# A two-layer graph attention kernel: other first loads, dense score matmuls, layer 2's attention scores by TensorE

## The edit

The first loads come in another order, with W1's transpose and W1 each cut into two halves over two queues, and att2 no longer broadcast. The matmuls that give W1's scores repeat their two columns 64 times; their results lie in the banks of `ps_z1` and `ps_pT`, and source and target columns now alternate. Two fillers follow them. ScalarE makes `bias1`. PE transposes W2 in step 1, ScalarE copies the transposes to SBUF, and PE makes layer 2's scores in step 2; DVE copies them in step 3. The fillers of the steps go from 3, 3, 3, 3 to 2, 0, 0, 2.

```diff
--- before.py
+++ after.py
@@ -29,7 +29,7 @@
     F, H, _ = att1_cols.shape
     HF = H * F
     DO = W2.shape[1]
-    WARM = 9
+    WARM = 8
     assert N == P and F == P and D % P == 0 and DO == D
     KC = D // P
     assert KC == 2
@@ -67,8 +67,10 @@
         bias2 = sb("bias2", [P, W2C])
         att1 = sb("att1", [P, H, 2])
         b1_all = sb("b1_all", [P, HG, HH * F])
-        att2_all = sb("att2_all", [P, 3, DO])
-        prod2 = sb("prod2", [P, 2, H, DO])
+        att2_rows = sb("att2_rows", [2 * KC, P])
+        att2_cols = sb("att2_cols", [P, 2, KC])
+        b2_all = sb("b2_all", [P, DO])
+        w2T = sb("w2T", [P, KC, H, P])
         ones = sb("ones", [P, P])
         ones_r = sb("ones_r", [P, P], F32R)
         ident = sb("ident", [P, P])
@@ -117,20 +119,31 @@
 
         ps_z2 = psum("ps_z2", [P, 512])
         ps_xl = psum("ps_xl", [P, HG, 512])
-        ps_z1 = psum("ps_z1", [P, H, P])
-        ps_pT = psum("ps_pT", [P, H, P])
+        ps_zp = psum("ps_zp", [P, KC, H, P])
+        ps_z1 = ps_zp[:, 0]
+        ps_pT = ps_zp[:, 1]
         ps_u = psum("ps_u", [P, H, P])
         ps_xl2 = psum("ps_xl2", [P, 512])
         ps_l2 = psum("ps_l2", [P, 512])
         ps_p2T = ps_l2[:, 0:P]
         ps_u2 = ps_l2[:, 0:DO]
-        ps_w1_scores = ps_l2[:, 0:KC * NS].rearrange("p (c j n) -> p c j n", c=KC, j=HG)
+        ps_w1_scores = ps_zp[:, :, :, 0:2].rearrange("p c (j h) s -> p (c j) h s", j=HG)
 
 
         w1_in = sem("w1_in")
+        w1_first_in = sem("w1_first_in")
         w1T_in = sem("w1T_in")
         b1_in = sem("b1_in")
         w2_in = sem("w2_in")
+        att2_in = sem("att2_in")
+        att2_made = sem("att2_made")
+        att2_done = sem("att2_done")
+        b2_in = sem("b2_in")
+        bias1_cleared = sem("bias1_cleared")
+        bias1_ready = sem("bias1_ready")
+        w2T_made = sem("w2T_made")
+        w2T_done = sem("w2T_done")
+        w2_scores_made = sem("w2_scores_made")
         consts_ready = sem("consts_ready")
         w1_hi_ready = sem("w1_hi_ready")
         w1_hi_first_ready = sem("w1_hi_first_ready")
...
@@ -193,6 +205,9 @@
         def live(g):
             return 0 <= g < B
 
+        def w1_score_columns(w):
+            return w[:, :, :, HH * F:GW].rearrange("p c j (h s) -> p (c j) h s", s=2)
+
         block = ctx.enter_context(nc.Block())
 
         @block.sync
@@ -227,8 +242,9 @@
                 if (t - STORE) % PAIR == PAIR - 1 and live(t - STORE):
                     store((t - STORE) // PAIR)
 
-            sp.dma_start(w1T[:].rearrange("p h c k -> p (h c k)"), W1T).then_inc(w1T_in, 16)
+            sp.dma_start(w1T[:, 0:HH].rearrange("p h c k -> p (h c k)"), W1T[:, 0:HH * D]).then_inc(w1T_in, 16)
             load_xT(0)
+            sp.dma_start(w1[:, 0].rearrange("p j n -> p (j n)"), W1[0:P]).then_inc(w1_first_in, 16)
             load_adj(0)
             sp.dma_start(w2[:, :, 0:DO], W2.rearrange("(h p) n -> p h n", p=P)).then_inc(w2_in, 16)
             load_xT(1)
...
@@ -332,7 +348,7 @@
                 act.wait_ge(xl_done, g + 1)
                 act.wait_ge(z1_made, g + 1)
                 for h in range(H):
-                    target = HH * F + HH + h % HH
+                    target = HH * F + 2 * (h % HH) + 1
                     last = nc.scalar.activation(lrelu1[:, g % 3, h], ps_z1[:, h, :], ACT.Prelu,
                                                 bias=xl[:, g % LR, h // HH, target:target + 1], alpha=NEG_SLOPE)
                 last.then_inc(lrelu1_done, 1)
@@ -390,42 +406,45 @@
                 if live(t - 7):
                     leaky2(t - 7)
                 if t == 0:
-                    act.wait_ge(w2_in, 16 * 2)
+                    act.wait_ge(w2_in, 16)
                     nc.scalar.copy(w2_hi[:, :, 0:DO], w2[:, :, 0:DO]).then_inc(w2_hi_ready, 1)
+                if t == 1:
+                    act.wait_ge(att2_made, 1)
+                    nc.scalar.copy(att2_cols[:], ps_xl2[:, 0:2 * KC].rearrange("p (s c) -> p s c", s=2)).then_inc(att2_done, 1)
+                    for c in range(KC):
+                        act.wait_ge(w2T_made, c + 1)
+                        nc.scalar.copy(w2T[:, c], (ps_pT, ps_u)[c][:, :, :]).then_inc(w2T_done, 1)
                 if t == 4:
-                    act.wait_ge(w2_scores_ready, 2 * H)
+                    act.wait_ge(w2_scores_ready, 1)
                     nc.scalar.copy(w2_hi[:, :, DO:W2C], w2[:, :, DO:W2C]).then_inc(w2_hi_ready, 1)
 
             act.dma_start(att1[:], att1_cols).then_inc(w1T_in, 16)
-            act.dma_start(w1[:].rearrange("p c j n -> p c (j n)"), W1.rearrange("(c p) n -> p c n", p=P)).then_inc(w1_in, 16)
+            act.dma_start(w1T[:, HH:H].rearrange("p h c k -> p (h c k)"), W1T[:, HH * D:H * D]).then_inc(w1T_in, 16)
+            act.dma_start(w1[:, KC - 1].rearrange("p j n -> p (j n)"), W1[P:D]).then_inc(w1_in, 16)
             act.dma_start(b1_all[:].rearrange("p j n -> p (j n)"), b1.partition_broadcast(P)).then_inc(b1_in, 16)
-            act.dma_start(att2_all[:].rearrange("p v n -> p (v n)"),
-                          att2_b2.partition_broadcast(P)).then_inc(w2_in, 16)
+            act.dma_start(att2_rows[:], att2_b2[0:2 * D].rearrange("(k p) -> k p", p=P)).then_inc(att2_in, 16)
+            act.dma_start(b2_all[:], att2_b2[2 * D:3 * D].partition_broadcast(P)).then_inc(b2_in, 16)
             act.wait_ge(consts_ready, 6)
 
             nc.scalar.activation(table_loaded[:], minus_one[:], ACT.Prelu, alpha=NEG_SLOPE)
-            act.wait_ge(w1_in, 16)
+            act.wait_ge(w1_first_in, 16)
             nc.scalar.copy(w1_hi[:, 0, :, 0:HH * F], w1[:, 0]).then_inc(w1_hi_first_ready, 1)
+            act.wait_ge(b1_in, 16)
+            act.wait_ge(bias1_cleared, 1)
+            nc.scalar.activation(bias1[:, :, 0:HH * F], b1_all[:], ACT.Identity, bias=ones[:, 0:1]).then_inc(bias1_ready, 1)
             for t in range(FIRST, STEPS):
                 step(t)
 
         @block.vector
         def _(dve):
-            done = [0]
-
-            def settle(last):
-                done[0] += 1
-                last.then_inc(setup_step, 1)
-                dve.wait_ge(setup_step, done[0])
-
-            def layer2_scores(h):
-                for s in range(2):
-                    nc.vector.tensor_tensor_reduce(prod2[:, s, h], w2[:, h, 0:DO], att2_all[:, s], 1.0, 0.0, ALU.mult, ALU.add,
-                                                   w2[:, h, DO + s:DO + s + 1]).then_inc(w2_scores_ready, 1)
+            def layer2_scores():
+                dve.wait_ge(w2_scores_made, 1)
+                nc.vector.tensor_copy(w2[:, :, DO:W2C], ps_xl2[:, 0:2 * H].rearrange("p (h s) -> p h s", h=H)).then_inc(w2_scores_ready, 1)
 
             def layer2_bias():
+                dve.wait_ge(b2_in, 16)
                 dve.wait_ge(colsum_made, 1)
-                nc.vector.tensor_tensor(bias2[:, 0:DO], att2_all[:, 2], ps_z2[:, 0:DO], ALU.subtract).then_inc(bias2_ready, 1)
+                nc.vector.tensor_tensor(bias2[:, 0:DO], b2_all[:], ps_z2[:, 0:DO], ALU.subtract).then_inc(bias2_ready, 1)
                 nc.vector.tensor_scalar(bias2[:, DO:W2C], ps_z2[:, DO:W2C], -1.0, None, ALU.mult).then_inc(bias2_ready, 1)
                 dve.wait_ge(bias2_ready, 2)
 
@@ -438,6 +457,8 @@
                 nc.vector.tensor_tensor(xl2[:, g % 3], ps_xl2[:, 0:W2C], bias2[:], ALU.add).then_inc(xl2_done, 1)
 
             def xl_out(g):
+                if g == 0:
+                    dve.wait_ge(bias1_ready, 1)
                 nc.vector.tensor_tensor(xl[:, g % LR], ps_xl[:, :, 0:GW], bias1[:], ALU.add).then_inc(xl_done, 1)
 
             def moments_begin(g):
@@ -459,7 +480,7 @@
                                                ALU.is_le, ALU.mult).then_inc(mask_done, 1)
 
             def mask_scores1(g):
-                source = ps_xl[:, :, HH * F:HH * F + HH].unsqueeze(3).broadcast_to([P, HG, HH, P])
+                source = ps_xl[:, :, HH * F:GW:2].unsqueeze(3).broadcast_to([P, HG, HH, P])
                 every_head = mask[:, g % MR].unsqueeze(1).unsqueeze(1).broadcast_to([P, HG, HH, P])
                 dve.wait_ge(mask_done, g + 1)
                 dve.wait_ge(xl_made, g + 1)
@@ -516,10 +537,8 @@
                     layer_norm(t - 12)
                 if live(t - 1):
                     xl_out(t - 1)
-                if t == 1:
-                    dve.wait_ge(w2_in, 16 * 2)
-                if 1 <= t < 1 + H:
-                    layer2_scores(t - 1)
+                if t == 3:
+                    layer2_scores()
                 if live(t - 8):
                     max2(t - 8)
                 if live(t - 3):
@@ -543,19 +562,17 @@
 
             dve.wait_ge(consts_ready, 6)
             nc.vector.tensor_copy(ones_r[:], ones[:])
-            settle(nc.vector.memset(bias1[:], 0.0))
+            nc.vector.memset(bias1[:], 0.0).then_inc(bias1_cleared, 1)
             dve.wait_ge(w1_in, 16)
             nc.vector.tensor_copy(w1_hi[:, KC - 1, :, 0:HH * F], w1[:, KC - 1]).then_inc(w1_hi_ready, 1)
```

(51 more changed lines are left out.)

## The computation

```python
def gat_layer(x, mask, W, a_src, a_dst, bias, concat):
    xl = (x @ W).reshape(B, N, H, F)
    asrc = jnp.einsum('bnhf,hf->bnh', xl, a_src)
    adst = jnp.einsum('bnhf,hf->bnh', xl, a_dst)
    e = jax.nn.leaky_relu(asrc[:, :, None, :] + adst[:, None, :, :], NEG_SLOPE)
    e = jnp.where(mask[..., None], e, NEG_INF)
    attn = jax.nn.softmax(e, axis=1)
    out = jnp.einsum('bsdh,bshf->bdhf', attn, xl)
    out = out.reshape(B, N, H * F) if concat else out.mean(axis=2)
    return out + bias
mask = (adj > 0) | jnp.eye(N, dtype=bool)[None]
h = jax.nn.elu(gat_layer(x, mask, W1, att_src1, att_dst1, b1, concat=True))
h = gat_layer(h, mask, W2, att_src2, att_dst2, b2, concat=False)
out = _layernorm(x + h, axis=-1)
```

## The kernel as it stood

| | before |
|---|---|
| time, median of 3 runs (lowest, highest) | 371.46 us (370.16, 371.72) |
| profiled execution, its own time | 371.37 us |
| its span | 369.6 us |
| PE busy | 357.2 us (97%) |
| ACT busy | 330.2 us (89%) |
| DVE busy | 318.7 us (86%) |
| POOL busy | 306.5 us (83%) |
| w1T from issue to landing (issued at 0.79 us) | 3.9 us |
| W1 from issue to landing (issued at 1.22 us) | 5.6 us |
| W2 from issue to landing (issued at 2.16 us) | 7.8 us |
| att2 and b2, broadcast, from issue to landing (issued at 2.23 us) | 8.7 us |
| PE busy from 60 to 340 us | 280.0 of 280.0 us |
| PE busy from 25 to 30 us | 3.09 of 5.00 us |

### Its profile

One profiled execution on the slowest core, in us unless ns is written; L12 is line 12 of the kernel. 1 busy time (PEld: TensorE's weight loads), 2 busy tenths in 40 slices (PEclk: granted clock), 3 DMA queues, 4 the chain that ended last, 5 costly groups with the idle time before them and its releaser, 6 DMA issues.

```text
span 369.6 us, 9296 instructions
## 1 busy us (share of the span) xinstructions
PE 357.2 (97%) x2882; PEld 349.8 (95%) x2882; DVE 318.7 (86%) x890; ACT 330.2 (89%) x1221; POOL 306.5 (83%) x623
## 2 busy tenths in 40 slices
PE   8979999999999999999999999999999999999982
PEld 8969999999999999999999999999999999999871
DVE  2986778988898999888999899899998988998885
ACT  2388999999999999999999999999999999999961
POOL 2859889888898899889899988988898888876961
PEclk9999999999999999999999999999999999999997
DMA  7631212233221332322123332312332211111112
GB/s 262 223 114 47 80 49 74 99 102 101 72 62 69 103 101 99 101 90 80 53 83 101 102 99 101 84 61 71 91 99 101 72 59 59 29 59 37 51 59 85
DMA packets 19856, 32.19 MB, mean 87 GB/s; under 512 B 2272, under 2 KB 6880, under 8 KB 19808
## 3 DMA queue, kind: packets, MB, share of 16 engines
q1 hardware_dynamic: 19104, 30.42, 25.7%
q10 hardware_dynamic: 704, 1.18, 0.9%
HBM read 23.20 MB, written 8.39 MB: 85 GB/s over the span
## 4 chain that ended last, share of the span: by engine, by line
PE 92%; DVE 4%; issue 1%; POOL 1%; ACT 1%; POOLq 0%; DVEq 0%
PE ps_xl L611 24%; PE ps_xl L586 24%; PE ps_u L636 15%; PE ps_pT L580 7%; PE ps_l L607 7%; PE ps_z L649 7%; PE ps_l L643 2%; PE ps_z L657 2%; PE ps_z L574 1%; PE ps_l L691 1%; DVE prod L423 1%; DVE masked L466 1%; DVE xl L441 0%; DVE resid L505 0%; POOL attn L263 0%
## 5 line engine op out<-in xcount | busy, mean ns | idle before, releaser
L277 POOL TENSOR_TENSOR hT_lo<-hT,hT_hi 128x256 fp32r<-128x256 f32 x128 | 94.2, 756 | 30.3 <-ACT hT_hi L347 29.8
L342 ACT ACTIVATE prob<-lrelu,negmax 128x128 f32<-128x128 f32 x256 | 103.1, 418 | 0.5 <-DVE negmax L482 0.5
L263 POOL TENSOR_SCALAR attn<-prob,rden 128x128 f32<-128x128 f32 x256 | 90.7, 372 | 6.1 <-DVE rden L498 4.1
L336 ACT ACTIVATE lrelu<-ps_z,xl 128x128 f32<-128x128 f32 x256 | 73.8, 380 | 3.7 <-PE ps_z L649 3.7
L636 PE MATMUL ps_u<-attn1T,xl 128*128 128x128 f32 x512 | 67.8, 275 | 0.1
L636 PEld LDWEIGHTS ps_u<-attn1T,xl 128*128 128x128 f32 x512 | 62.2, 192 | 0.4 <-DVE hT L477 0.4
L505 DVE SCALAR_TENSOR_TENSOR resid<-ps_l,rden,x_sb 128x256 f32<-128x256 f32 x64 | 31.0, 484 | 31.6 <-PE ps_l L607 31.4
L342 ACT ACTIVATION_READ_ACCUMULATOR prob<-lrelu,negmax 128x1 f32 x256 | 54.4, 213 | 0.0
L611 PE MATMUL ps_xl<-w_hi,hT_hi 128*128 128x258 f32 x256 | 53.2, 330 | 0.0
L251 POOL TENSOR_TENSOR xT_lo<-xT_sb,xT_hi 128x256 fp32r<-128x256 f32 x64 | 47.0, 734 | 3.4 <-DVE w_lo L555 3.1
L466 DVE TENSOR_TENSOR masked<-ps_xl,mask 128x512 f32<-128x512 f32 x64 | 42.4, 662 | 4.2 <-PE ps_xl L586 4.0
(11 more groups left out here) (67 smaller groups left out, 833.1 us busy)
## 6 DMA issues: line engine op xcount, KB each, us to landing
xT_sb<-in_xT_dram SPq DMA_DIRECT2D x32, 256.0 KB, 2.8
x_sb<-in_x_dram SPq DMA_DIRECT2D x32, 256.0 KB, 2.8
out_dram<-y_sb SPq DMA_DIRECT2D x32, 256.0 KB, 2.1
adj_sb<-in_adj_dram SPq DMA_DIRECT2D x32, 128.0 KB, 2.1
w1T<-in_W1T_dram SPq DMA_DIRECT2D x1, 512.0 KB, 3.9
w<-in_W_dram ACTq DMA_DIRECT2D x1, 512.0 KB, 5.6
w<-in_W_dram SPq DMA_DIRECT2D x1, 512.0 KB, 7.8
att_all<-in_att_b_dram ACTq DMA_DIRECT2D x1, 384.0 KB, 8.7
```

The costliest lines, as they stand in the source:

```text
L263: last = nc.gpsimd.tensor_scalar(attn1[:, g % 3, h], prob1[:, g % 2, h], rden1[:, g % 3, h:h + 1], 1.0, ALU.mult, ALU.mult)
L277: nc.gpsimd.tensor_tensor(hT_lo[:, g % 2, heads], hT[:, g % 2, heads], hT_hi[:, g % 2, heads].bitcast(F32), ALU.subtract).then_inc(h_lo_do ...
L336: last = nc.scalar.activation(lrelu1[:, g % 3, h], ps_z1[:, h, :], ACT.Prelu, bias=xl[:, g % LR, h // HH, target:target + 1], alpha=NEG_SLOPE)
L342: return nc.scalar.activation(prob1[:, b, h], lrelu1[:, g % 3, h], ACT.Exp, bias=negmax1[:, b, h:h + 1], accum_out=den1[:, b, h:h + 1])
```

## Timing with the edit

Run time stayed within half a per cent, down by 0.3%.

The changed kernel takes 369.84 us (median; 369.13 to 372.05), the kernel before 371.44 us in the same session (370.07 to 372.84). The ratio is 0.997, with a 95% interval of 0.9956 to 0.9983. The change makes the kernel faster by 0.3%. The profiled execution has a span of 368.1 us, 1.5 us under the 369.6 us of before.

A forecast was written before the change was run, and what follows sets the result against it. PE, back to back in mid-span, was taken as the bound, so only the ramp could give time. Gains of 1.8 and 0.2 us less costs of 0.15 and 0.66 us made 1.2 us: likeliest 370.2 us, range 368.9 to 371.6.

The forecast's parts named there:

- Nothing changes in the middle, only the ramp can give time: Middle of the span: PE is back to back and the diff touches nothing there, so gain comes only from the ramp.
- The fast pace comes during the scores, and graph 0's product is ready 1.8 us earlier: Start: dense scores end near 7.5 us, first three product groups near 10.1 us instead of 11.85; gain 1.8 us.
- The kernel before is slow until about 13 us: Start of the kernel before: PE runs slowly, four products of 260 columns taking 1.07 us there and 0.64 us later.
- The transposes cost 0.15 us in step 1, layer 2's score matmuls 0.66 us in step 2: Ramp steps 1 and 2: transposes of 1.26 us replace filler and wait; sixteen passes take 1.77 us instead of 1.11.
- Freeing VectorE of the reductions is worth some 0.2 us: Ramp: VectorE loses eight reductions, but PE's own loop has nearly the same period, freeing some 0.2 us ahead of the exponentials.
- The loads do not hold the start up: Start: the reordered loads should not delay the gain, as the same bytes of W1 and W1T come first.
- Sum: End of the ramp: moved ahead by 1.8 - 0.15 - 0.66 + 0.2 = 1.2 us, work unchanged from there.
- The way to the other side, 372.3 us: Ramp: no earlier fast pace, first product 0.7 us later, transposes and layer 2's scores add 0.8 us; no separate chance given.

## Review

### Why the prediction came true, and where it did not

The forecast was 370.2 us with a range of 368.9 to 371.6 us, and no change beyond 0.5% as the likeliest case. Measured were 369.84 us against 371.44 us, ratio 0.997 (0.9956 to 0.9983). The main cause of the gain is a shorter ramp, the stretch in which the pipeline fills: the first product of step 5 starts at 27.08 us in place of 28.55 us, and behind it the two kernels take nearly the same time. Two parts of the change shorten the ramp, and their effects overlap.

The first is that layer 2's score reductions left VectorE. Moved alone, they made the kernel 0.9978 (0.9962 to 0.9994) of the time before, and the whole change gave 0.9978 (0.9963 to 0.9993) in the same session. Of the two it is the one that showed a gain by itself.

The second is that the score matmuls for W1 are dense, behind which PE kept its fast pace. With them at 128 columns, each of five profiles had the three product groups of graph 0 (four matmuls each) at 0.64 to 0.74 us, and a granted clock of 1.00 behind the scores. With two columns, each of six profiles had at least one group at 1.07 us or more. Dense scores alone gave 0.9993 (0.9975 to 1.0012), no gain that the times resolve, though step 5 started at 27.18 us in the profile. In the changed kernel they are needed: putting only the two columns back brought it to 371.89 us, ratio 1.0012 (0.9993 to 1.003). Part of that loss lies in the rest of the new start: the move of layer 2's scores alone, also with two columns, was in another session faster than the kernel before. In a slow execution of it the two fillers ahead of the first product cost 0.85 us (8.77 to 9.62 us), and the masked scores of graph 0 on VectorE, an early mark of the ramp, started at 12.68 us, where a slow execution of the kernel before had 11.96 us. Of twelve executions nine were over 371.6 us with the two columns put back, and one was with the move alone; why more of them are slow was not isolated.

Point by point:

- *Nothing changes in the middle, only the ramp can give time.* Right. From the first product of step 5 to the last pair of products of attention and features it was 334.7 us before and 334.4 us after.
- *The fast pace comes during the scores, and graph 0's product is ready 1.8 us earlier.* Right in the profile of the changed kernel, with the size too large. The scores took 2.79 us, since the pace rose only near 7 us, and the product was complete at 10.38 us in place of 11.85 us: 1.47 us.
- *The kernel before is slow until about 13 us.* This step missed. It took the one profile for the rule (and counted eight warm-up products ahead of 8.91 us, where the kernel before has nine). Another execution of that kernel had its scores in 2.05 us and its masked scores at 10.34 us, earlier than the changed kernel, and then the granted clock fell to 0.50 from 9 to 12 us. So in part of the executions the dense columns do not bring the pace earlier; in the five profiles with them it was kept. The start of graph 0's work is then no earlier, and what is gained is gained in the steps behind it.
- *The transposes cost 0.15 us in step 1, layer 2's score matmuls 0.66 us in step 2.* Too much. Masked scores of graphs 0 and 1 were 3.19 us apart after and 3.32 us before, those of graphs 2 and 3 3.62 us against 3.17 us. From graph 0 to graph 4 it was 13.14 us against 12.83 us, a cost of 0.31 us in place of 0.81 us. The transposes filled 1.08 us of PE (13.50 to 14.58 us) and not 1.26 us, so that they cost nothing against filler and wait of 1.11 us (15.01 to 16.12 us). The sixteen passes filled 1.71 us (16.57 to 18.28 us), close to the 1.77 us forecast.
- *Freeing VectorE of the reductions is worth some 0.2 us.* This term was too small. The kernel before and the kernel with the reductions moved alone were met in executions with the same start (masked scores at 10.34 us, granted clock down from 9 to 12 us in both). Step 5 started at 27.99 us and 27.16 us, so the move was worth 0.83 us in this pair, with one filler fewer at the slow pace in it (1.06 us in place of 1.48 us, and the next masked scores 0.23 us earlier). Part of it is the same in all profiles: from graph 4's masked scores to step 5 it is 3.43 to 3.45 us in the six without reductions on VectorE and 3.74 to 3.80 us in the five with them, PE's wait for the attention being 0.3 us shorter. With dense scores, putting the reductions back made the way from graph 0's masked scores to step 5 17.19 us in place of 16.59 us. There a reduction of 0.42 us took up to 0.95 us when POOL worked on its low parts at the same time, and ScalarE then waited 0.84 us for a maximum. The first profile of the kernel before hid this: with the late start none of its reductions in steps 2 to 4 took more than 0.65 us, and its way was 16.59 us as well. That the late start is what spared them was seen, but not isolated.
- *The loads do not hold the start up.* Nearly right. PE waited 0.2 us for W1's transpose in the changed kernel and 0.8 us at most in a variant. With the old loads of W1 and its transpose PE started the scores at 4.75 us in place of 5.17 us, and the kernel took 369.44 us, ratio 0.9951 (0.9932 to 0.9969). The new order brings no gain.
- *Sum.* 1.2 us were forecast from 371.46 us. The two sessions gave 1.6 us (371.44 to 369.84) and 1.2 us (370.98 to 369.80). That it came out is in part luck. Between the first profile of either kernel the start was forecast 0.33 us too good (1.8 against 1.47 us). The way behind it was forecast 0.6 us too poorly: a loss of 0.15 + 0.66 - 0.2 = 0.61 us, where the way from graph 0's masked scores to step 5 was 16.59 us in both. And the time before is that of a kernel whose executions lie in two groups, of which the forecast knew one.
- *The way to the other side, 372.3 us.* Its two delays, 0.7 and 0.8 us on 371.46 us, add up to 373.0 us and not 372.3 us. No profile with dense columns showed it, but it is what the same kernel does with two: the slow pace stayed, the fillers (1.20 us) and slow products delayed the masked scores to 12.68 us, and that execution took 371.85 us.

The slow products start 0.87 us apart for four (9.91 to 10.78 us in the kernel before), 260 columns in 0.217 us or 1.2 columns in a ns, the lower of the two levels of 1.2 and 2.4 GHz; in the chain of the changed kernel twelve take 1.45 us, 0.121 us each or 2.15 columns in a ns, which only the upper one allows. The Trainium skill, "TensorE: Matmul & The Clock Gate", Part 1, says that a gate lets half or all of the clock's pulses through, by how busy the array has been recently, and that the point of change differs from run to run of one kernel. The traces agree on the two levels and on the difference from run to run: the kernel before had its sixteen two-column passes once in 2.05 us and twice in 3.41 us. What makes the pace fall was not isolated. In the ramps of the eleven profiles it fell or stayed low behind two-column scores only, but gaps of PE differ too: in the changed kernel with two columns it fell near 7.8 us, with no gap behind the scores and a wait of 0.84 us ahead of them, and dense scores with a wait of 0.50 us ahead of them kept it. In the kernel before, reductions with nothing on POOL took 0.42 us and one beside POOL's low parts 0.95 us. "SBUF — State Buffer" of the Trainium skill, section "SBUF: two separate sides", says that VectorE with two inputs in SBUF and a GpSimd operation that reads SBUF take turns at a shared pair of ports. The 0.95 us against 0.42 us fit that, but no run took POOL's work away.

What each part gives is known only roughly. Each of the two taken back from the changed kernel cost it its gain or most of it: 1.0012 (0.9993 to 1.003) with two columns, 0.9993 (0.9975 to 1.001) with the reductions on VectorE. In the profiles the ramp ended at 27.18 us with the dense scores alone, at 27.16 us with the move alone, and at 27.08 and 27.34 us with both, so the two do not add up. The slower executions of the kernels with dense columns (3 of 20 over 371.3 us in the changed kernel, 5 of 12 over 371.8 us with dense scores alone) were not profiled, so it is open whether the pace falls in them too. Whether the first bias on ScalarE and the earlier split of the small columns bring anything was not tried by itself.

### What to carry to other kernels

A matmul with two columns counts as busy in the profile, and yet PE's pace fell or stayed low behind sixteen such passes. Where a few of them stand just ahead of the main work, it is worth trying to repeat their columns until they are dense: the price was small (sixteen dense passes took 2.10 to 3.12 us, sixteen two-column ones 1.91 to 3.58 us), and in the five profiles with dense columns the products behind them kept the fast pace. It is no gain by itself until the total says so, as dense scores alone did not make this kernel measurably faster. When the times of one kernel fall into two groups, take a profile of each before explaining a difference of the same size; one profile is a sample. And a reduction that looks hidden on an engine with slack can still be on the path once what hid it has been made faster: here moving the reductions off VectorE was forecast at 0.2 us and gave more.

### What the runs showed of the hardware

- The granted clock of the profile read 1.00 from 0 to 12 us in the kernel before, while its passes ran at the lower level (four products in 1.07 us): in this slow start the column does not show the pace, and the durations do. It did show the later falls, 0.50 in stretches between 8 and 12 us in three two-column profiles, after the pace had once risen.
- The pace stood at the lower level while PE was busy all the time by the profile. In the third profile of the kernel before the clock fell at 9.0 us and stayed at 0.50 to 12 us, with PE busy 1.00 of 1.00 us from 9 to 10 us; what PE had done before was sixteen two-column matmuls (2.05 us), a gap of 0.41 us, eight passes of products at the fast pace and a gap of 0.17 us. In the changed kernel with two columns it fell near 7.8 us with no gap since the start of the scores at 5.58 us.
- The fall at the end of the kernel costs time too. The last pair of products of attention and features took 0.70, 0.86, 0.99 or 1.22 us in different executions, as the clock fell behind or ahead of it, and this spread of 0.5 us is as large as most of the effects studied here.
